# A decoder on eight cores: the norm after the thought stage without its idle TensorE products

**Trace summary.** One profiled execution on the slowest core, in us unless ns is written; L12 is line 12 of the kernel. 1 busy time (PEld: TensorE's weight loads), 2 busy tenths in 40 slices (PEclk: granted clock), 3 DMA queues, 4 the chain that ended last, 5 costly groups with the idle time before them and its releaser, 6 DMA issues. The chain is left out here.

```text
span 424.4 us, 6859 instructions; the slowest of 8 cores (421.3 to 424.4 us)
## 1 busy us (share of the span) xinstructions
PE 377.8 (89%) x2324; PEld 292.5 (69%) x2324; DVE 286.3 (67%) x770; ACT 241.9 (57%) x548; POOL 177.6 (42%) x152
## 2 busy tenths in 40 slices
PE   5957987899799489799999999999999879999993
PEld 4542332388687377577888988998888578987672
DVE  1479999977866637999786698655366895434313
ACT  2598776504200147956669678776626688982221
POOL 0049989816100033594967677564202523000000
PEclk9885999999855588788888888888879999999998
DMA  6498500009900035511644733642007960000000
GB/s 129 157 284 252 175 0 1 0 4 247 334 36 4 0 79 145 129 61 64 123 100 125 175 76 101 148 103 70 6 1 205 268 141 3 0 2 2 0 1 14
DMA packets 27880, 39.93 MB, mean 94 GB/s; under 512 B 16076, under 2 KB 17900, under 8 KB 26733
## 3 DMA queue, kind: packets, MB, share of 16 engines
q1 hardware_dynamic: 27845, 39.49, 34.3%
HBM read 37.70 MB, written 0.21 MB: 89 GB/s over the span
## 5 line engine op out<-in xcount | busy, mean ns | idle before, releaser
L1892 DVE SCALAR_TENSOR_TENSOR s_acc<-psum,s_conv,s_acc 128x255 f32<-128x255 f32 (+2 forms) x96 | 38.8, 474 | 18.5 <-ACT s_acc L1708 18.5
L409 POOL TENSOR_TENSOR m_drive<-m_dtu,m_b_all 128x1024 f32<-128x1024 f32 x15 | 36.2, 2418 | 25.0 <-DVE m_dtu L662 25.0
L535 PE MATMUL psum<-m_read,ident 128*128 128x512 f32 x64 | 34.9, 674 | 11.0 <-DVE m_read L686 11.0
L1638 PE MATMUL psum<-s_ring_out,s_yg 128*128 128x256 f32 x128 | 37.2, 444 | 1.0 <-DVE s_yg L1947 1.0
L675 DVE TENSOR_TENSOR_SCAN m_state<-psum,m_drive 128x1024 f32<-128x1024 f32 x16 | 36.5, 2281 | 0.6 <-ACT psum L601 0.6
L601 ACT ACTIVATE psum<-m_dt,m_a 128x255 f32<-128x255 f32 x64 | 26.6, 463 | 10.2 <-DVE m_state L675 10.2
L1638 PEld LDWEIGHTS psum<-s_ring_out,s_yg 128*128 128x128 f32 x128 | 27.5, 224 | 5.9 <-issue 1.7
L535 PEld LDWEIGHTS psum<-m_read,ident 128*128 128x128 f32 x64 | 11.9, 206 | 26.6 <-DVE m_read L686 16.3
L1556 PE MATMUL psum<-x_feat,s_ring_in 128*128 128x256 f32 x96 | 28.3, 449 | 0.0
L1708 ACT ACTIVATE s_acc<-psum,s_conv 128x256 f32<-128x256 f32 x32 | 16.3, 559 | 19.4 <-PE psum L167 12.5
L1845 POOL TENSOR_TENSOR s_sq_sum<-s_sq_sum,s_sq 128x512 f32<-128x512 f32 x15 | 20.8, 1386 | 9.7 <-ACT s_sq L1762 9.5
(11 more groups left out here) (389 smaller groups left out, 1083.3 us busy)
## 6 DMA issues: line engine op xcount, KB each, us to landing
s_ring_in<-in_s_w_in SPq DMA_DIRECT2D x32, 256.0 KB, 3.7
x_w_gu<-in_x_w_gu SPq DMA_DIRECT2D x1, 4224.0 KB
s_ring_out<-in_s_w_out SPq DMA_DIRECT2D x16, 256.0 KB, 4.0
x_w_dn<-in_x_w_dn SPq DMA_DIRECT2D x1, 2112.0 KB
f_d_w<-in_f_d_w SPq DMA_DIRECT2D x2, 1024.0 KB, 12.6
m_b_all<-m_bc_dram SPq DMA_DIRECT2D x4, 512.0 KB, 6.0
s_w_bc<-in_s_w_bc SPq DMA_DIRECT2D x1, 2048.0 KB, 12.1
a_w_q<-in_a_w_q SPq DMA_DIRECT2D x1, 2048.0 KB, 17.6
```

The lines of the kernel that those rows point to most:

```text
L409: return eng.tensor_tensor(drive[:, n % SLOTS, :, :], dtu[:, :, :], b_all[:, n, :].unsqueeze(1).broadcast_to([P, MC, TOK]), ALU.mult)
L535: mm = pe.matmul(psum[:, Y + h, :], sh.ident[:, :], read[:, n % 2, part, :].rearrange("p m n -> p (m n)"), start=False, stop=n == MS - 1, ...
L1638: mm = pe.matmul(bank(OUT)[:, t, :], yg[:, i % 2, f, t * P:(t + 1) * P], w_out[:, i % RING_OUT, f, :], start=i == 0 and t == 0 and f == 0, ...
L1892: ins = v.scalar_tensor_tensor(out=dst[:, f, back:SEQ], in0=bank(b)[:, f, 0:SEQ - back], scalar=k.conv[:, row, SK - 1 - back:SK - back], i ...
```

**Old kernel.**

- time, median of 3 runs: 424.98 us (424.89 to 425.13)
- the profiled execution: 426.12 us, span 424.4 us on its slowest core (core 6)
- spans of the cores: 421.3 to 424.4 us
- mean granted clock: 0.856 on core 6 (0.856 to 0.863 over the cores)
- TensorE (PE) busy: 377.8 us, 89%
- VectorE (DVE) busy: 286.3 us, 67%
- ScalarE (ACT) busy: 241.9 us, 57%
- GpSimd (POOL) busy: 177.6 us, 42%
- all products of ones (L222): 110 records, 17.3 us

**Reference program.**

```python
def _L0_ffn_ref(x, ...):                       # the thought stage
    x_norm = layer_norm(x, in_gamma, in_beta)
    thought = x_norm[:, -1, :] @ agg_w + agg_b
    for _ in range(K_STEPS):                   # 4 steps
        t = layer_norm(thought, pn_gamma, pn_beta)
        t = jax.nn.gelu(t @ d1_w + d1_b, approximate=False)
        thought = thought + (t @ d2_w + d2_b)
    broadcast = (thought @ bc_w + bc_b)[:, None, :]
    gate = jax.nn.sigmoid(x @ gate_w + gate_b)
    out = x + gate * broadcast
    return layer_norm(out, out_gamma, out_beta)
...
    x = _layernorm(x + _L0_ffn_ref(x, ...), axis=-1)
    x = _layernorm(x + _L1_attn_ref(x, ...), axis=-1)
```

**Modification.** The norm that ends the thought stage calls `tensor` with its defaults (`busy=(0, 0)`), so TensorE runs neither the ten products ahead of the transposes nor the three behind them. The other norms are as they were.

```diff
--- before.py
+++ after.py
@@ -1197,7 +1197,7 @@
                 mm = pe.matmul(psum[:, BC, 0:DM], thought[:, k:k + 1].broadcast_to([P, P]), a.bc_w[:, k, :],
                                start=False, stop=k == KC - 1, skip_group_check=True)
             mm.then_inc(bc_mm, 1)
-            norm.tensor(pe, busy=(10, 3), spare=BC + 1)
+            norm.tensor(pe)
 
         @block.scalar
         def _(act):
```

**After the run.** The kernel now needs 1.4% less time.

The kernel after the change took 418.77 us (median of 4, 418.68 to 420.74), the kernel before 424.94 us (424.53 to 425.13): a ratio of 0.986 with a 95% interval of 0.984 to 0.988. It became faster by some 6 us. The forecast was 426.3 us, slower by 1.3 us.

What follows compares the result with a forecast made beforehand. VectorE was taken to bound the kernel where the change acts. A loss of 1.5 us at SSD's opening less 0.2 us given back made +1.3 us, 426.3 us, range 425.0 to 428.2.

Steps and rivals of the forecast that it cites:

- What bounds and what leaves the path: Norm before SSD: VectorE bounds, idle products only fill TensorE's wait; transposes at most 0.1 us earlier, stage boundary within 0.2 us.
- The later rise of the clock: SSD's opening: full clock only near 158.5 us, some 1.7 us of TensorE work lost, about 1.5 us passed on.
- The clock of 0.81 in SSD: In SSD: the clock's fall to 0.81 near 161 us may come later, giving back about 0.2 us.
- The strongest way to the other side: SSD: full clock still lasts 9 us, TensorE wins back 1.1 us or more, 424.8 us; faster at all given 0.07.

**Why the prediction was wrong.**

The forecast was 426.3 us, slower by 1.3 us; measured were 418.8 us, faster by 6.2 us.

**The main cause.** With the idle products, TensorE stepped out of the stage boundary, idle for 1.4 us, into SSD's real products at full clock. Some 5 us later the granted clock went to 0.81 on pairs of neighbouring cores (0 and 1, 2 and 3, and so on) and stayed there for about 160 us, nearly all of SSD. Without them the real products open at 0.50 and rise to 1.00 under load, and the 0.81 never comes. By their mean granted clock, 77 of 100 pairs of cores had that stretch in 25 executions of the kernel before; after the change none of 16; with the same thirteen products moved forward, so that they ended 9 us ahead of SSD's first product and the clock was back at 0.50 there, none of 8, and 418.9 us. A core of the kernel before took 422.1 us with the stretch and 413.3 us without: 8.8 us.

**What bounds and what leaves the path** (VectorE bounds the norm, the idle products hide in its wait, the stage boundary stays): right. From the transposes' start to the dt product it was 2.86 us before, on the slowest core, and 2.94 after.

**The later rise of the clock** (3.4 to 3.6 us after the start of the dt product, SSD's first; 1.5 us lost ahead of the transposes of the cumulated sums): right in size. The rise came 3.3 to 3.8 us after that start on five cores and 5.4 to 5.8 us on three, and dt product to transposes grew from 6.93 to 8.46 us in the mean, +1.53. Over the whole kernel a core took 1.9 us more than one of the kernel before that had no stretch (415.2 us against 413.3).

**The clock of 0.81 in SSD** is the step that failed. The prediction took it for a property of the stage, which would come near 161 us in any case (on that core it came at 160.2) and at most a little later, for 0.2 us back. It was an event that the kernel before has and the changed one has not: at 0.81 dt product to the next norm took 164.6 us in the mean, without it 157.4, and the 1.5 us lost at the opening are inside the latter. So the term was not -0.2 but about -8.8 us, and the sum 1.9 - 8.8 = -6.9 us a core. The time moved by 6.2, as the slowest cores of both kernels also differ by other delays.

**The strongest way to the other side** was named as full clock that lasts 9 us, for 1.1 us won. Its direction was right and its length was wrong: full clock lasted through the whole stage, with dips. The sign was in the page before. Its row of the granted clock reads 8 in nearly all of SSD and 9 in the attention and experts, where TensorE is just as busy, and in most of the stage that opens the kernel. A level that one dense stage has and another doesn't asks for a cause, and each slice at 8 was worth a fifth of TensorE's speed in a stage that TensorE bounds.

The level itself, 0.81 in the profile, is 0.8125 in the trace's records, or 13/16. The Trainium skill, "TensorE: Matmul & The Clock Gate", Part 1 (the HAM clock gate), describes a peak-current limiter that takes a die to 13/16 within about 5 to 20 us once three of its cores run dense matmuls, holds it while the load lasts, and isn't tripped by all-ones operands. In this case the level agrees, the delay roughly (4.4 to 6.5 us behind the dt product where it began at the opening), and idle products of ones in themselves didn't start it. Three things differ, and there the measurement decides: it took pairs of cores one by one, not a die, all eight cores ran SSD after the change, 157 us, at 1.00 but for its first 3 to 6 us and some dips to 0.50, with no limit at all, and it let go after 159 to 162 us whether the load ended or not. Where it began late, at 208 us, that was at 368 us in the midst of the attention, with TensorE busy in all of the 6 us on either side.

**What of the cause is shown and what isn't.** That it takes full clock at the opening, and not the products as such, is shown by the thirteen moved early (none of 8 pairs), and by one execution in which TensorE was held back 2 us at the boundary: the one pair that still had 1.00 went to 0.81, the three that had lost it did not. All the traces together say the same: of 13 pairs that stepped out of the idle gap into real products at full clock and kept it, 8 went to 0.81 at the opening and 2 later; of 15 pairs with a core at 0.50 in the first 2 us, none did; of 12 pairs with products of ones between the gap and the real products, none did. For executions without a trace only the mean clock is known: 0 of 24 pairs had the stretch in the two kernels whose traces opened at 0.50 throughout, but 2 of 8 with only the three products behind the transposes left out, and at which clock those 2 opened is not known.

That loads and GpSimd are not needed for it is shown by holding most loads and all of GpSimd's work back until TensorE's first x projection was done: a pair went to 0.81 before either had started, and by their mean clocks 25 of 32 pairs had the stretch with the loads held alone, 8 of 12 with both.

Full clock at the opening alone isn't sufficient: with products of ones placed between the boundary and the first real product, 3 of 32 pairs had the stretch, and the kernel before with ten such products took 417.7 us (two of three executions; the third took 449.7, with two of the 3 pairs). The kernel also runs such products, 84 records, at three other places, before and after the change; at two of them the next products follow within 0.8 us at full clock, and ahead of the kernel's first stage the gap is up to 1.4 us, as ahead of SSD. No stretch began at any of the three in any trace, and why SSD differs from that first stage is open. That it is the step from idle into real data that counts there fits all of this but is argued: what the chip senses was not measured, and ScalarE, which starts at the boundary as well, was never held back. Open stays why a quarter of the pairs escape with everything the same, and why two pairs went to 0.81 as late as 179 and 208 us when loads and GpSimd were held back.

**What to carry to other kernels.**

Products that keep the clock up ahead of a dense stage can cost more than they bring: here they saved a core 1.9 us against the kernel without them, and where the stretch came it cost the core 8.8 us. Read the granted clock of every dense stage and of every core before pricing a change to it; a level of 0.81 in one stage and 1.00 in another that is as dense is an event with a beginning, and what stands some 5 us ahead of that beginning is worth an experiment (here it was the opening in 8 of the 10 traced pairs that opened at full clock behind the idle gap and had the stretch). As the time is the slowest core's, one limited pair in four is enough, so count pairs over several executions, not medians alone.

**What the runs showed of the hardware.**

- A limit of the granted clock at 0.81 works on pairs of neighbouring cores and lasts 159 to 162 us whenever it begins (at 157, 179 or 208 us), through dips to 0.50 and across the end of the stage.
- It costs a core 8.8 us of 413.3 in this kernel.
- Three products of ones (0.8 to 1.3 us) between the transposes and the boundary decided whether the clock survived the opening: with them eight of eight cores ran the dt product at 1.00, without them it was back at 0.50 on seven of eight before the dt product's end.
- Ten products of ones behind the boundary (2.5 us), beside the thirteen ahead of it, let in the traced execution all eight cores run the opening and all of SSD at full clock but for dips, from the dt product to the next norm in 153.8 us in the mean, against 157.4 after the change.
